# Half 0 of the tokens one step in front of half 1, from the first attention to the tanh groups

**Profiler page.** How to read it: one execution, slowest core, us unless ns; L and a number is a source line. 1 busy time by engine, 2 the same in 40 slices (tenths; PEclk the granted TensorE clock), 3 DMA queues, 4 the chain that set the end, 5 groups by cost and what they waited for, 6 DMA issues and landing times. The chain is left out here.

```text
span 442.7 us, 5096 instructions
## 1 busy us (share of the span) xinstructions
PE 336.3 (76%) x1907; PEld 154.3 (35%) x1907; DVE 313.5 (71%) x803; ACT 173.3 (39%) x169; POOL 55.6 (13%) x94
## 2 busy tenths in 40 slices
PE   3889789699678999998266798996770197689285
PEld 2632457554542222222124443232330073223052
DVE  5684679959779866897698682166479865906975
ACT  1316123034219998998344303430455201065000
POOL 4520047400050000001000111000000001100000
PEclk9889989959889999999877899998885578899769
DMA  5700000000000000000000000000000000000001
GB/s 162 287 1 1 0 0 2 1 1 0 1 1 1 0 1 0 2 0 1 0 1 0 1 1 1 0 1 0 0 2 0 0 0 0 1 0 1 0 2 47
DMA packets 3811, 5.81 MB, mean 13 GB/s; under 512 B 764, under 2 KB 3018, under 8 KB 3786
## 3 DMA queue, kind: packets, MB, share of 16 engines
q1 hardware_dynamic: 3208, 5.46, 3.5%
q10 hardware_dynamic: 578, 0.02, 0.1%
HBM read 4.94 MB, written 0.52 MB: 12 GB/s over the span
## 5 line engine op out<-in xcount | busy, mean ns | idle before, releaser
L1060 POOL TENSOR_TENSOR rstd<-veps,minus_half 128x4 f32<-128x4 f32 x22 | 22.3, 1014 | 322.5 <-DVE veps L1173 322.5
L1289 DVE RECIPROCAL rden<-ps 128x256 f32<-128x256 f32 x12 | 21.0, 1752 | 36.1 <-PE ps L491 36.1
L396 PE MATMUL ps<-ones_bf 128*128 128x512 bf16 x139 | 40.7, 442 | 0.0
L878 ACT ACTIVATE eT<-ps 103x2048 f32<-103x2048 f32 (+2 forms) x16 | 30.0, 1876 | 26.8 <-PE ps L476 26.8
L861 ACT ACTIVATE yT<-ps 128x512 f32<-128x512 f32 x12 | 7.1, 599 | 79.1 <-PE ps L404 79.1
L1547 DVE TENSOR_SCALAR wide<-qT,textT 128x512 f32<-128x512 f32 x85 | 35.2, 481 | 3.7 <-ACT eT L962 3.3
L700 PE MATMUL ps<-yT,blob 128*128 128x512 f32 x54 | 30.1, 639 | 0.0
L1283 DVE TENSOR_REDUCE smax<-ps 128x16 f32<-128x1232 f32 (+1 forms) x24 | 28.1, 1224 | 1.6 <-PE ps L442 1.2
L404 PE MATMUL ps<-blob,y 128*128 128x128 f32 x80 | 15.9, 340 | 14.1 <-DVE y L1190 13.1
L1190 DVE TENSOR_SCALAR y<-x_sb,mv,rstd 128x128 f32<-128x128 f32 x64 | 19.2, 362 | 8.0 <-POOL rstd L1060 7.9
L962 ACT ACTIVATE wide<-wide 128x2048 f32<-128x2048 f32 (+1 forms) x12 | 22.2, 1866 | 4.1 <-DVE wide L1547 4.1
(11 more groups left out here) (284 smaller groups left out, 665.3 us busy)
## 6 DMA issues: line engine op xcount, KB each, us to landing
blob<-blob_dram SPq DMA_DIRECT2D x2, 896.0 KB, 7.7
blob<-blob_dram SPq DMA_DIRECT2D x1, 647.0 KB, 6.9
blob<-blob_dram SPq DMA_DIRECT2D x1, 640.0 KB, 3.9
blob<-blob_dram SPq DMA_DIRECT2D x1, 580.0 KB, 5.0
x_sb<-x_dram SPq DMA_DIRECT2D x2, 256.0 KB, 3.2
out_dram<-x_sb SPq DMA_DIRECT2D x2, 256.0 KB, 2.3
blob<-blob_dram SPq DMA_DIRECT2D x1, 492.0 KB, 5.8
maskT_words<-mask_dram SPq DMA_DIRECT2D x1, 77.0 KB
```

The costliest lines, as they stand in the source:

```text
L396: nc.tensor.matmul(ps[:, bank, :], ones_bf[:], bc(ones_bf[:].unsqueeze(1), [P, 4, P]), start=True, stop=True)
L878: nc.scalar.activation(eT[0:c1 - c0, p, :, :], ps[0:c1 - c0, 0:4, :], ACT.Exp).then_inc(s.exp_ready, 1)
L1060: nc.gpsimd.tensor_tensor(rstd[:, h], veps[:, h], minus_half[:, h], ALU.pow).then_inc(s.rstd_ready, 1)
L1289: own.do(V.reciprocal(rden[:, n], sums_at(b)[:, n]))
```

**Starting point.**

| what | value |
|---|---|
| time, median of 3 (range) | 448.4 us (442.88 to 450.98) |
| the profiled execution: time, span | 444.52 us, 442.7 us |
| TensorE busy | 336.3 us (76%) |
| VectorE busy | 313.5 us (71%) |
| ScalarE busy | 173.3 us (39%) |
| GpSimd busy | 55.6 us (13%) |

**Reference program.**

```python
x = x + L0_xattn(layernorm(x), ctx)      # self attention on the diagonal, cross attention with 8 heads, relu layer of 512
#   x1 = ln(t + sa); x2 = ln(x1 + ca @ mha_out); return ln(x2 + relu(x2 @ lin1 + b) @ lin2 + b)
x = x + L0_ffn(layernorm(x))             # 8 experts, the top two of the softmax gate
#   mixed = sum over the top 2 of p_e * silu(t @ expert_e + b_e); return mixed @ combine
x = x + L1_xattn(layernorm(x), ctx, keymask)
#   h = tanh(ctx_t @ Ws + feat_f @ W + b) for every token f and context token t
#   rho = h . w; att = softmax over t; txt = att @ ctx; return tanh(txt . Wcw) * feat + tanh(txt . Wcb)
x = x + L1_ffn(layernorm(x))             # 8-bit activations, ternary weights
x = x + L2_xattn(...); x = x + L2_ffn(...)   # 16 heads; 4-bit weights
x = x + L3_xattn(...); x = x + L3_ffn(...)   # 16 heads; e2m3 weights and activations
```

**Patch.** The steps of the first three blocks are taken apart by half, on all engines alike. lin1 and lin2, the gates, the experts, the mixing, the residual and the norm before the tanh stage run for half 0 first; what half 1 still lacks of the last steps is put among the tanh groups. Groups 0 to 2 of the tanh stage get their sums from ScalarE, as the bias of four activations of 128x512. The rounding of the e2m3 weights and the ternary scales go in front of VectorE's first division in the first attention; the values of the third attention are made ahead of the first. The transposed 4-bit and e2m3 weights are copied by ScalarE ahead of the tanh stage, by VectorE before that. The bias rows are loaded from SyncE's queue, 18 filler matmuls come at the start, the fillers "norm 2" (4) and "block 1" (8) are gone. In the last attention part of half 0's rounding moves behind the second division. The diff, cut to its core (TensorE, ScalarE, GpSimd, VectorE in this order):

```diff
 BY_PE = [[4, 10, 16], [2, 8, 14, 19]]
+BY_ACT = [[0, 1, 2], []]
+VALUES = [(0, 0), (0, 1), (2, 1), (2, 0), (1, 0), (1, 1)]
 
...
-            values(0, 1, 7)
-            turned_and_projected(1, (0, 1), yT[1], "wq0", (4, 5))
-            attention(0, False, "wo0", "mha", yT[1])
-            pe.wait_ge(s.tabs_ready, 1)
-            nc.tensor.matmul(ps[:, 6, 0:3], ones[:], tabs[:], start=True, stop=True).then_inc(s.tsum_psum, 1)
-            values(1, 0, 7)
...
-            keep_busy("norm 2", 0)
-            transposes(2, (2, 3))
-            pe.wait_ge(s.yT_ready, 6)
...
+            values(0, 1, 6, 2)
+            values(2, 1, 5)
+            values(2, 0, 7)
+            turned_and_projected(1, (0, 1), yT[1], "wq0", (4, 5), VALUES.index((2, 1)) + 1)
+
+            def magnitudes():
+                pe.wait_ge(s.tabs_ready, 1)
+                pe.wait_ge(s.mT_ready, 2)
+                nc.tensor.matmul(ps[:, 7, 0:3], ones[:], tabs[:], start=True, stop=True).then_inc(s.tsum_psum, 1)
...
+            attention(0, False, "wo0", "mha", yT[1], magnitudes, projected_rows, lambda: values(1, 0, 3))
+            values(1, 1, 0)
...
-            keep_busy("block 1", 7)
-            transposes(3, (0, 1))
-            pe.wait_ge(s.yT_ready, 8)
-            loaded(pe, "experts")
-            for t in range(NT):
-                ins = nc.tensor.matmul(ps[:, 2, t * EXPERTS:(t + 1) * EXPERTS], yT[1][:, tile(t)], W("gate"), start=True,
-                                       stop=True)
-            ins.then_inc(s.gate_psum, 1)
-            pe.wait_ge(s.v_read, 5)
...
+            def gates(half):
+                pe.wait_ge(s.yT_ready, 6 + half + 1)
+                for t in range(TB):
+                    ins = nc.tensor.matmul(ps[:, 2 + half, t * EXPERTS:(t + 1) * EXPERTS], yT[1][:, tile(TB * half + t)],
+                                           W("gate"), start=True, stop=True)
+                ins.then_inc(s.gate_psum, 1)
+
...
+            loaded(pe, "lin1")
+            transposes(2, (2, 3), (0,))
+            pe.wait_ge(s.yT_ready, 5)
+            lin1(0)
+            pe.wait_ge(s.v_read, 5)
+            transposes(2, (2, 3), (1,))
+            for t in range(TB):
+                lin2(t)
+            pe.wait_ge(s.yT_ready, 6)
+            lin1(1)
+            loaded(pe, "experts")
+            lin2(4)
+            lin2(5)
+            pe.wait_ge(s.v_read, 6)
+            transposes(3, (0, 1), (0,))
+            lin2(6)
+            gates(0)
+            lin2(7)
+            for t in range(TB):
+                experts(t)
+            pe.wait_ge(s.row_ready, 1)
+            transposes(3, (0, 1), (1,))
+            gates(1)
+            experts(4)
+            experts(5)
+            turn_mixed(0)
+            experts(6)
+            combine(0)
+            experts(7)
...
-            values(2, 1, 7)
-            keep_busy("block 2", 6)
-            turned_and_projected(4, (0, 1), yT[0], "w1", (2, 3))
+            pe.wait_ge(s.w2q_ready, 1)
+            pe.wait_ge(s.w3q_ready, 1)
+            pe.wait_ge(s.gate_sub, 2)
+            for n in range(9):
+                ins = nc.tensor.transpose(ps[:, (5, 1, 3)[n // 4], tile(n % 4)], w2q[:, tile(n)], ident)
+            ins.then_inc(s.w2T_psum, 1)
+            nc.tensor.transpose(ps[:, 3, P:2 * P], w3q[:], ident).then_inc(s.w3T_psum, 1)
+            keep_busy("block 2", 0)
...
+            feature_rows(0)
+            features(0)
...
+            pe.wait_ge(s.weights_ready, 1)
             sums(by_pe[0], (0, 1))
+            turn_mixed(1)
+            combine(1)
+            pe.wait_ge(s.feat_ready, 1)
+            sums(by_pe[0], (2, 3))
...
-                    if g < 2:
-                        sums(by_pe[0], (2 + g,))
...
+                    if g == 6:
+                        feature_rows(1)
+                    if g == 10:
+                        features(1)
...
+            hidden_layer(0)
+            hidden_layer(1)
+            copy_T(3, yT[1], (0, 1), halves=(0,))
+            gate_exps(0)
+            for t in range(TB):
+                silu(t)
+            copy_T(3, yT[1], (0, 1), halves=(1,))
+            gate_exps(1)
+            silu(4)
+            silu(5)
+            mixed_turned(0)
+            silu(6)
...
+            act.wait_ge(s.w2T_psum, 1)
+            act.wait_ge(s.w3T_psum, 1)
+            for n, bank in enumerate((5, 1, 3)):
+                w = 4 * P if n < 2 else P
+                nc.scalar.activation(w2T[:, 4 * n * P:4 * n * P + w], ps[:, bank, 0:w], ACT.Copy)
+            nc.scalar.activation(w3T[:], ps[:, 3, P:2 * P], ACT.Copy).then_inc(s.weights_ready, 1)
+            copy_T(4, yT[0], (0, 4), halves=(0,))
+            act.wait_ge(s.proj_psum, 3)
+            nc.scalar.activation(featT[:, 0:HALF], ps[:, 2, :], ACT.Identity, bias=col("b1"),
+                                 scale=1.0).then_inc(s.feat_ready, 1)
...
+                if g in by_act:
+                    if g == by_act[0]:
+                        act.wait_ge(s.text_ready, 1)
+                        act.wait_ge(s.feat_ready, 1)
+                    for j in range(k):
+                        at = b * SK + ROWS * j + i
+                        ins = nc.scalar.activation(hid[g % 4][:, j, :], featT[:, b * S:(b + 1) * S], ACT.Tanh,
+                                                   bias=textT[:, at:at + 1], scale=1.0)
...
+                if g == 0:
+                    mixed_turned(1)
+                if g == 8:
+                    copy_T(4, yT[0], (0, 4), halves=(1,))
...
             keys_of_heads(0)
-            pool.wait_ge(s.y_ready, 2)
-            loaded(pool, "ln3b")
-            nc.gpsimd.tensor_tensor(x_sb[:], x_sb[:], bc(W("ln3b").unsqueeze(1), [P, NT, P]), ALU.add)\
-                .then_inc(s.x_shifted, 1)
...
                 own.do(nc.gpsimd.tensor_copy(colrep[:, n, :], bc(col(c), [P, P])))
-
-            rstd_of()
+            pool.wait_ge(s.y_ready, 2)
+            loaded(pool, "ln3b")
+            nc.gpsimd.tensor_tensor(x_sb[:], x_sb[:], bc(W("ln3b").unsqueeze(1), [P, NT, P]), ALU.add)\
+                .then_inc(s.x_shifted, 1)
...
             own.do(nc.gpsimd.tensor_scalar(wq, wq, -MAGIC, 1.0, ALU.add, ALU.mult))
+            rstd_of((0,))
             nc.gpsimd.tensor_tensor(wq, wq, bc(bmax[:].unsqueeze(2), [P, nb, 32]), ALU.mult).then_inc(s.w2q_ready, 1)
             pool.wait_ge(s.w2q_ready, 1)
+            rstd_of((1,))
             rstd_of((0, 0, 1, 1))
 
...
                 take_rows(0)
-                scale_rows(0, rows, to_pe)
-                first_half()
+                if a > 0:
+                    scale_rows(0, rows, to_pe)
+                for work in first_rows:
+                    work()
                 divide(1)
+                if a == 0:
+                    scale_rows(0, rows, to_pe)
+                for work in divided:
+                    work()
                 take_rows(1)
+                for work in second_rows:
+                    work()
                 scale_rows(1, rows, to_pe)
...
 
             normalise(lambda t: ps[:, 2 + t // 4, tile(t % 4)], lambda half: dve.wait_ge(s.sa_rows, half + 1))
             values(0, 0, 6)
-            values(0, 1, 7)
...
-            attention(0, True, [magnitude_sums, block_steps, lambda: block_scales(W("w3"), 0, P, w3scr)], lambda: None)
-            ternary_scales()
-            values(1, 0, 7)
-            e2m3_weights()
+            attention(0, True, [magnitude_sums, block_steps, lambda: block_scales(W("w3"), 0, P, w3scr), e2m3_weights,
+                                ternary_scales], second_rows=[lambda: values(1, 0, 3)])
...
-            for half in range(2):
-                scale_rows(half, x_tiles)
-            values(1, 1, 4)
-            values(2, 0, 5)
-            dve.wait_ge(s.gate_psum, 1)
...
-            add = add_rows(s.moe_rows, (2, 3))
-
-
-            normalise(x_tiles, add)
-            values(2, 1, 7)
+
+            add_moe = add_rows(s.moe_rows, (2, 7))
+
+            third_norm(0)
+            scale_rows(0, x_tiles)
+            gate_maxima(0)
+            third_norm(1)
+            gate_weights(0)
+            scale_rows(1, x_tiles)
+            weighted_pair(0)
+            gate_maxima(1)
+            weighted_pair(1)
+            gate_weights(1)
+            add_moe(0)
+            statistics(0, x_tiles)
+            weighted_pair(2, range(0, 4))
+            scale_rows(0, x_tiles)
+            weighted_pair(2, range(4, EXPERTS))
+            weighted_pair(3)
             dve.wait_ge(s.text_ready, 1)
...
-                    if g == 1:
-                        features(1)
-                    if g == 2:
-                        dve.wait_ge(s.ternary_ready, 1)
+                    if g == 4:
+                        add_moe(1)
+                        statistics(1, x_tiles)
+                    if g == 6:
+                        scale_rows(1, x_tiles)
+                    if g == 14:
+                        dve.wait_ge(s.proj_psum, 4)
```

(148 more changed lines are left out.)

215 lines of the change are left out of this document (83 added, 132 removed).

**Predicted.** The prediction saw a chain between TensorE, VectorE and ScalarE with no engine full, up to a nearly gapless tanh stage. First tanh 23 us earlier, less 3 us given back, nets 20 us: 428 us, range 418 to 438.

**Outcome.** Change in run time: -4.6%.

The changed kernel takes 425.48 us (median of 4 runs, 421.89 to 428.28) against 449.35 us for the kernel before, run beside it: a ratio of 0.9537, 95% interval 0.9477 to 0.9597. By the medians the change saves 23.9 us, by the ratio 20.8. The profiled execution took 421.89 us, span 420.1 us against 442.7 us.

What follows compares the result with a forecast made beforehand.

Steps and rivals of the forecast that it cites:

- the third norm of half 0: VectorE's norm after lin1 and lin2: predicted to start at about 68.5 us instead of 75.6, 7 us earlier.
- the first silu: ScalarE's first silu, after half 0's gates: predicted at about 85 us instead of 98.2, 13 us earlier.
- the first tanh: Start of ScalarE's tanh stage: predicted at about 110 us instead of 133.3, 23 us earlier.
- Its mechanism: Half 0 runs through alone, without waiting for half 1, so the tanh stage begins earlier and ends earlier; net 20 us.
- The experts' pace: Between first silu and tanh stage: experts keep their pace, with half 0's mixing, combine, residual and norm under the last experts.
- the filler matmuls ahead of the gates: On TensorE: half 0's gates need neither these nor half 1's norms, part of the first silu's 13 us lead.
- the e2m3 rounding: On VectorE: operations stretched to 2.17 us each beside GpSimd move into the 5.86 us wait for the first sums.
- What was given back: Costs set against the lead: three tanh groups by bias activations and some copies on ScalarE, together 3 us.
- ScalarE's three groups: Tanh stage: three groups in four bias activations each, priced as a cost, about 2.5 us for 1.9.
- The way to the other side: GpSimd's weights due before the second attention norm slow VectorE; half 1's norm and residual delay tanh groups: 449 us if gain vanishes.

**Why the prediction was right, and where it was not.**

The forecast was 428 us, range 418 to 438, faster by over 2%; the measured time is 425.48 us against 449.35.

**The main cause.** From lin1 to the tanh groups half 0 runs one step in front of half 1. With that order taken out of the changed kernel and all the rest left, the time was 443.37 us, so the order is worth 17.9 of the 23.9 us. It works in two ways. Half 1's steps run under half 0's next ones, and the first tanh group, from which ScalarE runs almost without gaps, starts at 107.65 us in place of 133.30. And TensorE waits less for both halves, so that its clock in the profiled execution was at 2.4 GHz from 53 to 116 us, where before it was a mix with 1.2 GHz (0.84 in the mean) ahead of the first silu and behind the last. With both halves in step again but 68 more fillers in TensorE's waits the time was 434.05 us: some 9 of the 17.9 us are the clock, some 9 the overlap. So the clock's part could also be had without the lead, by fillers; the overlap's part did not come with them.

**The landmarks.** The prediction put the third norm of half 0 at 68.5 us, the first silu at 85, the first tanh at 110. They came at 64.0, 78.0 and 107.7. Its mechanism was right. Its sizes were not: 3.5 us of each lead are there already at the first exponential of the first attention, which the sum did not hold at all. Without them the leads are 8.1, 16.7 and 22.1 us against a forecast of 7, 13 and 23.

**The experts' pace.** The prediction had the experts keep it, and they did not. From the first silu to the last it took 21.6 us in place of 15.0, since the fifth silu waited behind half 1's norm and gates: ScalarE ended the fourth at 85.4 us and began the fifth at 91.47. So the gates came sooner than forecast and the experts took longer, and that the first tanh was so near the forecast is in part luck.

**The term that was left out: the clock.** The prediction counted the filler matmuls ahead of the gates as something that half 0's gates need no longer wait for, and took every other duration of TensorE from the rows as it stood. It did not ask what clock those rows ran at, and the fillers ahead of the gates were no wait: they were over 3.64 us before half 0's norm came. The 18 new fillers at the start alone are worth about 3 us: without them the time was 428.59 us and the first exponential at 33.15 us against 30.26, though the ranges of the times overlap (426.32 to 430.67, 421.89 to 428.28). Here is what the clock does to one step, the first expert's pair of f32 matmuls, in TensorE's timeline of the kernel before, with the wait and the granted clock (0.50), and then of the changed one (1.00):

```profile
87.45 1.11 PE L404 MATMUL ps<-blob,y 128*128 128x128 f32 x4 [3.64 <-DVE y L1190]
...
94.46 1.92 PE L652 MATMUL ps<-blob,yT 128*128 128x512 f32 x2
```

```profile
94.00:97.00 3.00, 3.00 (x7) 1.54 (x7) 2.27 (x7) 1.54 (x2) 0.00 (x0) 0.50 0.00 0
```

```profile
75.83 1.02 PE L674 MATMUL ps<-blob,yT 128*128 128x512 f32 x2
```

```profile
75.00:78.00 3.00, 3.00 (x15) 1.76 (x15) 2.50 (x14) 1.55 (x3) 0.53 (x1) 1.00 0.01 3
```

In the kernel before TensorE had waited 3.64 us for a norm at 84 to 87 us and ran at 1.2 GHz here; in the changed one it came straight from lin2 and ran at 2.4. The Trainium skill, page "TensorE: Matmul & The Clock Gate", section "What's actually happening", says that the gate follows how busy TensorE has lately been. These rows agree, 1.92 against 1.02 us.

**The term that bought nothing by itself: the e2m3 rounding.** The prediction counted its move among the causes of the earlier third norm, with nine operations stretched to 2.17 us each beside GpSimd. 2.17 us is the longest of them; the nine took 9.6 us together. Moved alone in the kernel before, the same operations took at most 0.29 us each, the time was 446.5 us against 448.88, and the third norm came no sooner (42.4 us behind the first exponential, 41.8 before): VectorE waited 11.40 us for lin2 in place of 0.32. The profile before said so: the wait that ended last was TensorE's, and as long as lin2 comes no sooner, work taken off VectorE buys only the 0.32 us. Whether the changed kernel needs the move, since its lin2 comes 11.6 us earlier, no run shows. That the operations with two inputs stretch is as the Trainium skill has it on the page "SBUF — State Buffer", section "Who interferes with whom": a VectorE instruction with two inputs in SBUF contends with a GpSimd instruction that reads SBUF. The trace agrees for six of the seven such operations (0.58 to 2.17 us, 0.29 us away from GpSimd); one took 0.30 us there too.

**What was given back.** Forecast 3 us, measured 3.5: the tanh stage from its first to its last group takes 78.6 us after 75.0. But the prediction called ScalarE's three groups a cost for that reason (about 2.5 us each for 1.9; they took 2.56). With them back on VectorE the time was 433.36 us, 7.9 more: the first tanh came 3.5 us later, and ScalarE waited 4.19 us for group 2, whose sums stand behind half 1's residual. A slower way to make the first groups was the faster one here, since it needs neither VectorE's sums nor TensorE's, and both engines still work on half 1.

**The way to the other side** (GpSimd's weights ahead of the second norm, VectorE's extra work among the groups) did not come about. GpSimd had the power for half 0 at 48.7 us and VectorE came for it at 51.0; among the groups ScalarE waited 0.33 and 0.45 us for VectorE's sums. Half 1's tail under those groups is worth 9.5 us: put ahead of them it made the time 434.96 us.

**What stays open.** The two halves of the 17.9 us are known to some 3 us only (9.3 and 8.6 by the medians, 7.9 and 12.2 by the profiled spans, 11.2 and 6.7 by the ratios). The 7.9 us of the three groups include that of an earlier place for half 1's residual and of a lower clock (0.66 at 110 to 120 us). Of the 6.0 us that the change saves without the lead (449.35 to 443.37), about 3 are the fillers at the start; the rest, among it the order in the first and the last attention and the copies by ScalarE, was not measured part by part.

**What to carry to other kernels.**

When a chain of short steps goes from engine to engine with no engine full, split it and let one part lead by a step: the gain is the overlap and, about as much again here, a TensorE that has work of the other part in its waits and more often keeps its clock. Before a step's duration is put in a sum, read the granted clock of the rows that it is taken from. And when an engine's work is to be moved away, look first at what ends the wait behind it: where that was another engine, as lin2 here, moving it gains only that wait (0.32 us), until the other engine comes sooner.

**What was not expected of the hardware.**

- 18 filler matmuls while TensorE waits for its first load changed the clock later. Without them the granted clock was 0.70 at 15 to 20 us in the changed kernel and the first exponential came at 33.15 us; in five profiles with them it was 0.81 to 1.00 there and the exponential came at 30.26 to 31.60 us. It varies from one execution to the next: two profiles of the start before the change have 0.66 and 1.00 at 15 to 20 us, and the second has 0.50 at 20 to 25 us.
- Fillers are cheap in a wait: 68 more of them (16, 36 and 16) brought the kernel with both halves in step from 443.37 to 434.05 us, and its four runs lay within 0.43 us of each other, against 6.0 us for ten runs without.
- Taking the experts' gates in two parts gives ScalarE two more table loads of 1.28 us, between the fourth and the fifth silu. With the wait for half 1's gates between them, the last silu's lead shrinks to 13.7 us (113.22 to 99.57 us) from the first one's 20.2.
